# Attention and mixture of experts: the softmax's division moved to a layout with tokens in the free dimension, products at every fourth unit, the shift's parts on Pool

### What does this kernel compute?

```python
def reference(...):                       # x is 2 x 1024 x 128, 16 heads of 8
    mod = (_silu(L0_c) @ L0_wmod).reshape(L0_c.shape[0], 6, 1, -1)
    sa, ca, ga, sb, cb, gb = (mod[:, 0], mod[:, 1], mod[:, 2], mod[:, 3], mod[:, 4], mod[:, 5])
    ga = (2 * (ga >= 0) - 1) * jnp.maximum(jnp.abs(ga), 0.25)
    gb = (2 * (gb >= 0) - 1) * jnp.maximum(jnp.abs(gb), 0.25)
    h = _layernorm(x, axis=-1) * (1 + ca) + sa
    x = x + ga * attention(h)
    h = _layernorm(x, axis=-1) * (1 + cb) + sb
    x = x + gb * ffn(h)
    return x

def attention(x):
    q = (x @ Wq.T + bq).reshape(B, T, H, D)
    k = (x @ Wk.T + bk).reshape(B, T, H, D)
    v = (x @ Wv.T + bv).reshape(B, T, H, D)
    q = apply_rope(q)
    k = apply_rope(k)
    scores = jnp.einsum('bthd,bshd->bhts', q, k) / np.sqrt(D).astype(x.dtype)
    attn = jax.nn.softmax(scores, axis=-1)
    out = jnp.einsum('bhts,bshd->bthd', attn, v).reshape(B, T, C)
    return out @ Wo.T + bo

def ffn(x):                               # 16 experts, 4 chosen, all 16 computed and weighed
    probs = jax.nn.softmax(x @ router_w + router_b, axis=-1)
    topw, topi = jax.lax.top_k(probs, 4)
    topw = topw / jnp.sum(topw, axis=-1, keepdims=True)
    ...
        hmid = jax.nn.gelu(x @ w1e + b1e, approximate=False)
        return (acc + (hmid @ w2e + b2e) * ce[:, None], None)
```

### What was edited?

The sums stay with tokens in the free dimension. The values matrices get eight columns of ones instead of one (`D:2 * D`), so that eight rows of `bank_o` hold the denominator, once for each of the head's eight rows of sums. After each step the SyncE queue copies the sums of four heads from `oT` to `attnT` and their denominators to a new tile `den`, in eight DMAs (`bring_sums`). Once the four steps of a block are in, VectorE takes the reciprocal of the whole 128 x 512 tile (`invert_sums`) and Pool multiplies (`divide_block`); for the last block this covers the first three groups of heads, and the last group goes the old way over `turn_sums`, `divide` and `turn_attention`. The turning of the sums in each step, of the attention of blocks 0 to 2, and the copies behind it are gone.

Products stand behind units 13, 17, 21, 25, 29 and, of the step before, 1, 4 and 8, the same in every step. SKEW goes from 6 to 7. The two parts of the shift are made on Pool (`split_shift`), and VectorE turns them after one more maximum. Pool stages the values two steps ahead of the weights that it cuts.

```diff
@@ -43,7 +43,7 @@
 RING = 24
 NBUF = 3
 EB = 3
-SKEW = 6
+SKEW = 7
 Q_ROWS = (slice(0, 5, 2), slice(1, 4, 2), slice(5, 6))
...
@@ -55,19 +55,17 @@
-PV_AT = ({13: 0, 16: 1, 19: 2, 22: 3, 28: 4, 31: 5}, {14: 0, 17: 1, 20: 2, 23: 3, 26: 4, 29: 5},
-         {15: 0, 18: 1, 21: 2, 24: 3, 27: 4, 30: 5})
-PV_BEFORE = ({1: 6, 4: 7}, {2: 6, 5: 7}, {0: 6, 3: 7})
-SUMS_AT = (10, 8, 9)
-OUT_AFTER = 6
+PV_AT = {13: 0, 17: 1, 21: 2, 25: 3, 29: 4}
+PV_BEFORE = {1: 5, 4: 6, 8: 7}
+OUT_AFTER = 10
 WS = 4
-CHAIN_IN = {22: (("turn", 0), ("turn", 1)), 23: (("turn", 2),), 25: (("out", 0),), 26: (("out", 1),), 28: (("out", 2),)}
-LAST_ORDER = {0: (("before", 6),), 1: (("before", 7),), 2: (("turn", 0),), 3: (("turn", 1),), 4: (("sums", 0), ("route", 0)),
-              5: (("turn", 2),), 6: (("products", 0), ("route", 1)), 7: (("products", 1),), 8: (("route", 2),),
-              9: (("products", 2),), 10: (("products", 3),), 13: (("products", 4),), 14: (("products", 5),)}
+CHAIN_IN = {24: 0, 27: 1, 28: 2}
+LAST_ORDER = {0: (("before", 5),), 1: (("before", 6),), 2: (("before", 7),), 3: (("turn", 0),), 4: (("turn", 1),),
+              5: (("route", 0),), 6: (("products", 0), ("turn", 2)), 7: (("route", 1),), 8: (("products", 1),), 9: (("route", 2),),
+              10: (("products", 2),), 11: (("products", 3),), 13: (("products", 4),), 14: (("products", 5),)}
 SUMS_PAIR = 3
 ROUTE_PAIR = 10
...
@@ -150,7 +148,8 @@
         shift_parts = [sb(f"shift_parts{i}", [P, NSHIFT, MAXU], BF16) for i in range(NBUF)]
         shift_T = [sb(f"shift_T{i}", [P, NSHIFT * MAXU], BF16) for i in range(NBUF)]
         rden = sb("rden", [P, BT * HG])
-        attn = sb("attn", [P, NT, C])
+        den = sb("den", [P, NBLK, TB])
+        attn = sb("attn", [P, BT, C])
         rw_sb = sb("rw_sb", [P, E])
         rb_sb = sb("rb_sb", [P, E])
...
@@ -355,19 +358,8 @@
-        def by_steps(eng, first, count, body):
...
+        SUMS = 2 * HG * 16
...
@@ -433,6 +425,17 @@
                 low = half * HALF + SROW
                 sp.dma_start(Qs[p][low:low + NSHIFT, :, :].rearrange("p h t -> p (h t)"),
                              shift_rows[p, :, :, :].rearrange("e r t -> e (r t)")).then_inc(shift_in[p], 16)
+
+        def bring_sums(sp, n):
+
+
+
+            block, low = n // NG, n % NG * HG * D
+            sp.wait_ge(oT_ok, n + 1)
+            for hh in range(HG):
+                place = slice(low + hh * D, low + (hh + 1) * D)
+                sp.dma_start(attnT[place, block, :], oT[hh * VW:hh * VW + D, :]).then_inc(sums_in, 16)
+                sp.dma_start(den[place, block, :], oT[hh * VW + D:hh * VW + 2 * D, :]).then_inc(sums_in, 16)
         def load_raw(sp, e):
...
@@ -572,16 +575,12 @@
             bring_shift(sp, 1, 1)
             store_cut(sp, 0)
             load_raw(sp, 1)
-            with sp.Fori(0, LOOPS) as i:
-                for k in range(1, 1 + NBUF):
-                    stage(sp, i * NBUF + (k + 2), (k + 2) % NBUF)
-                    bring_shift(sp, i * NBUF + (k + 1), (k + 1) % NBUF)
-                    store_cut(sp, i * NBUF + k)
-                    load_raw(sp, i * NBUF + (k + 1))
-            stage(sp, NSTEP - 1, (NSTEP - 1) % NBUF)
-            bring_shift(sp, NSTEP - 2, (NSTEP - 2) % NBUF)
-            store_cut(sp, NSTEP - 3)
-            load_raw(sp, NSTEP - 2)
+            for n in range(1, NSTEP - 2):
+                stage(sp, n + 2, (n + 2) % NBUF)
+                bring_sums(sp, n - 1)
+                bring_shift(sp, n + 1, (n + 1) % NBUF)
+                store_cut(sp, n)
+                load_raw(sp, n + 1)
             store_cut(sp, NSTEP - 2)
             load_raw(sp, NSTEP - 1)
...
@@ -594,8 +593,10 @@
             sp.wait_ge(score_mm, (NSTEP - 2) * UNITS)
             load_weights(sp, 2, 2, 0)
             load_weights(sp, 3, 3, 0)
+            bring_sums(sp, NSTEP - 3)
             bring_shift(sp, NSTEP - 1, (NSTEP - 1) % NBUF)
             store_cut(sp, NSTEP - 1)
+            bring_sums(sp, NSTEP - 2)
             sp.wait_ge(combT_ok, 1)
             store_comb(sp, 0, 0, KT)
...
@@ -668,7 +670,7 @@
                 low_parts(k)
             pool.wait_ge(zeroed, N_ZEROED)
             for p in range(NBUF):
-                pool.memset(Vs[p][:, :, :, D:D + 1], 1.0).then_inc(vones_ok, 1)
+                pool.memset(Vs[p][:, :, :, D:2 * D], 1.0).then_inc(vones_ok, 1)
             pool.wait_ge(vones_ok, NBUF)
             def stage_v(b, m, p):
...
@@ -680,16 +682,28 @@
                                    bv_sb[:, heads].rearrange("p (h d) -> p h d", h=HG).unsqueeze(1)
                                    .broadcast_to([P, KT, HG, D]), ALU.add).then_inc(v_staged, 1)
-            def stage_cut(b, m, p):
-
-                stage_v(b, m, p)
-                cut_weights(pool, m)
+            def divide_block(n, rows):
+
+                pool.wait_ge(inverse_ok, n + 1)
+                pool.tensor_tensor(attnT[0:rows, n, :], attnT[0:rows, n, :], den[0:rows, n, :], ALU.mult).then_inc(divided, 1)
+
+            def split_shift(m):
+
+                q = m % NBUF
+                pool.wait_ge(max_ok, (m + 1) * MAXU)
+                pool.tensor_tensor(shift_parts[q][:, 0, :], neg_max[q][:, :], ones_w[:, 0:MAXU], ALU.mult).then_inc(shift_hi, 1)
+                pool.wait_ge(shift_hi, m + 1)
+                pool.tensor_tensor(shift_parts[q][:, 1, :], neg_max[q][:, :], shift_parts[q][:, 0, :],
+                                   ALU.subtract).then_inc(shift_lo, 1)
             pool.wait_ge(in_v, 16 * N_V)
-            for b in range(B):
-                pool.wait_ge(v_ok, 2 * (b + 1))
-                if b == 1:
-
+            pool.wait_ge(v_ok, 2)
+            for m in range(NBUF - 1):
+                stage_v(0, m, m)
+            split_shift(0)
+            for m in range(NSTEP):
+                if m == 2 * NG - NBUF + 1:
+                    pool.wait_ge(v_ok, 2 * B)
                     pool.wait_ge(mod_ok, N_MOD)
                     pool.wait_ge(in_consts, 16 * N_CONST)
                     for c in range(B):
...
@@ -701,7 +715,14 @@
                         r = slice(c * KT, (c + 1) * KT)
                         pool.tensor_tensor(x_sb[:, r, :], x_sb[:, r, :],
                                            bo_g[:, c, :].unsqueeze(1).broadcast_to([P, KT, C]), ALU.add).then_inc(xbias_ok, 1)
-                by_steps(pool, b * 2 * NG, 2 * NG, lambda m, p, b=b: stage_cut(b, m, p))
+                later = m + NBUF - 1
+                if later < NSTEP:
+                    stage_v(later // (2 * NG), later, later % NBUF)
+                cut_weights(pool, m)
+                if m + 1 < NSTEP:
+                    split_shift(m + 1)
+                if m > NG and m % NG == 2:
+                    divide_block(m // NG - 1, P)
             pool.wait_ge(in_late, 16 * N_LATE)
...
@@ -710,6 +731,8 @@
             for n in range(NBLK):
+                if n == NBLK - 1:
+                    divide_block(n, (NG - 1) * HG * D)
                 pool.wait_ge(eps2, n + 1)
                 r = slice(n * BT, (n + 1) * BT)
                 pool.tensor_tensor(rstd[:, r], veps[:, r], neg_half[:, r], ALU.pow).then_inc(rstd2, 1)
...
@@ -814,6 +837,7 @@
                     if not summed and u >= OUT_AFTER:
                         summed = True
                         act.wait_ge(pv_mm, n * KT)
+                        wait(act, sums_in, SUMS * (n - 1))
                         act.copy(oT[:, :], bank_o[:, :]).then_inc(oT_ok, 1)
             def last_act_step(n):
...
@@ -829,14 +853,17 @@
                                    scale=float(D) ** -0.5).then_inc(exp_ok, 2)
                     if j == SUMS_PAIR:
                         act.wait_ge(pv_mm, n * KT)
+                        act.wait_ge(sums_in, SUMS * (n - 1))
                         act.copy(oT[:, :], bank_o[:, :]).then_inc(oT_ok, 1)
                     if j == ROUTE_PAIR:
                         route_exp(0)
             def out_projection(n):
-                act.wait_ge(a_tr, n + 1)
-                act.copy(attnT[:, n, :], bank_w[n]).then_inc(aT_ok, 1)
+
+                low = (NG - 1) * HG * D
+                act.wait_ge(a_tr, 1)
+                act.copy(attnT[low:, n, :], bank_w[n][low:, :]).then_inc(aT_ok, 1)
             def modulate_h2(n):
...
@@ -887,6 +914,7 @@
                 gelus(p, k, k, p, n)
                 if k == 0:
                     act.wait_ge(pv_mm, NSTEP * KT)
+                    act.wait_ge(sums_in, SUMS * (NSTEP - 1))
                     act.copy(oT[:, :], bank_o[:, :]).then_inc(oT_ok, 1)
                     out_projection(NBLK - 1)
                 if k == 4:
...
@@ -1015,40 +1043,37 @@
             def turn_shift(m, q):
-                dve.wait_ge(max_ok, (m + 1) * MAXU)
-                dve.tensor_copy(shift_parts[q][:, 0, :], neg_max[q][:, :]).then_inc(shift_hi, 1)
-                dve.wait_ge(shift_hi, m + 1)
-                dve.tensor_tensor(shift_parts[q][:, 1, :], neg_max[q][:, :], shift_parts[q][:, 0, :],
```

(97 more changed lines are left out.)

### What did one profiled run look like?

One profiled execution on the slowest core, in us unless ns is written; L12 is line 12 of the kernel. 1 busy time (PEld: TensorE's weight loads), 2 busy tenths in 40 slices (PEclk: granted clock), 3 DMA queues, 4 the chain that ended last, 5 costly groups with the idle time before them and its releaser, 6 DMA issues.

```text
span 612.0 us, 9869 instructions
## 1 busy us (share of the span) xinstructions
PE 553.2 (90%) x3099; PEld 254.7 (42%) x3099; DVE 539.4 (88%) x820; ACT 462.6 (76%) x815; POOL 97.1 (16%) x135
## 2 busy tenths in 40 slices
PE   4775899799999999999999999988899999999996
PEld 3342122122222222122222223435676788888884
DVE  7699889979999999899999995669794999999996
ACT  1531578578888888788888884677875899999995
POOL 2661220210222062102210231100000000000000
PEclk9877599799999998899999988899998999999999
DMA  6389041232343124213431343013244544545322
GB/s 196 81 195 303 19 105 54 54 91 46 76 104 99 51 63 107 81 38 92 106 92 47 72 150 130 0 29 122 70 68 142 186 143 128 165 135 162 99 87 69
DMA packets 52952, 62.11 MB, mean 101 GB/s; under 512 B 7276, under 2 KB 34684, under 8 KB 52904
## 3 DMA queue, kind: packets, MB, share of 16 engines
q1 hardware_dynamic: 50456, 58.37, 35.1%
q10 hardware_dynamic: 2448, 3.15, 1.4%
HBM read 45.46 MB, written 15.99 MB: 100 GB/s over the span
## 4 chain that ended last, share of the span: by engine, by line
PE 45%; DVE 38%; ACT 9%; issue 3%; DMA 2%; POOL 1%; SPq 1%; ACTq 0%; DVEq 0%; POOLq 0%
DVE neg_max L1013 18%; PE bank_o L1307 17%; DVE g_sb L1193 11%; PE bank_e L1294 9%; PE bank_m L1284 6%; ACT g_hi L883 5%; DVE g_lo L1201 5%; PE bank_m L1253 2%; ACT prob L810 2%; DMA cb<-comb_rows 1%; PE bank_m L1452 1%; PE bank_e L1465 1%; PE bank_e L1462 1%; PE bank_m L1453 1%; PE bank_m L1454 1%
## 5 line engine op out<-in xcount | busy, mean ns | idle before, releaser
L1013 DVE TENSOR_REDUCE neg_max<-bank_m 128x1 f32<-128x1024 f32 x256 | 295.7, 1213 | 20.4 <-PE bank_m L1284 19.4
L810 ACT ACTIVATE prob<-bank_e 128x512 f32<-128x512 f32 x480 | 251.0, 605 | 76.7 <-PE bank_e L1294 76.0
L1284 PE MATMUL bank_m<-Ks,Qs 48*128 48x512 bf16 x512 | 141.9, 414 | 24.7 <-DVE neg_max L1013 22.2
L1294 PE MATMUL bank_e<-Qs,Ks 50*128 50x512 bf16 x480 | 146.5, 402 | 5.3 <-ACT prob L810 4.4
L1307 PE MATMUL bank_o<-prob,Vs 128*32 128x512 f32 x1024 | 142.2, 629 | 1.8 <-ACT prob L810 1.3
L1294 PEld LDWEIGHTS bank_e<-Qs,Ks 50*128 50x128 bf16 x480 | 36.9, 95 | 155.3 <-ACT prob L810 133.6
L1193 DVE TENSOR_TENSOR g_sb<-g_sb,cb 128x512 f32<-128x512 f32 x128 | 83.2, 691 | 13.8 <-ACT g_sb L874 7.1
L883 ACT CAST g_hi<-g_sb 128x512 fp32r<-128x512 f32 x128 | 78.4, 623 | 19.4 <-DVE g_sb L1193 13.7
L874 ACT ACTIVATE g_sb<-bank_m,bias 128x512 f32<-128x512 f32 x128 | 85.8, 688 | 5.9 <-PE bank_m L1454 5.9
L1201 DVE TENSOR_TENSOR g_lo<-g_sb,g_hi 128x512 fp32r<-128x512 f32 x128 | 83.1, 690 | 5.8 <-ACT g_hi L883 0.7
L482 POOL TENSOR_TENSOR high_w<-raw_w,ones_w 128x256 fp32r<-128x256 f32 x32 | 20.0, 626 | 257.5 <-DMA raw_w<-in_w 257.5
(11 more groups left out here) (161 smaller groups left out, 460.9 us busy)
## 6 DMA issues: line engine op xcount, KB each, us to landing
cb<-comb_rows SPq DMA_DIRECT2D x64, 256.0 KB, 3.3
Qs<-q_rows SPq DMA_DIRECT2D x32, 192.0 KB, 4.1
Ks<-k_rows SPq DMA_DIRECT2D x31, 192.0 KB, 4.5
raw_w<-in_w SPq DMA_DIRECT2D x32, 128.0 KB, 2.4
high_rows<-high_w SPq DMA_DIRECT2D x16, 256.0 KB, 2.1
low_rows<-low_w SPq DMA_DIRECT2D x16, 256.0 KB, 2.5
w_hi<-high_rows SPq DMA_DIRECT2D x16, 256.0 KB, 2.7
w_lo<-low_rows SPq DMA_DIRECT2D x16, 256.0 KB, 3.0
```

The source lines that it names most:

```text
L810: act.activation(prob[:, at:at + wide, :], bank_e[:, bank * TB:(bank + wide) * TB].rearrange("p (a t) -> p a t", t=TB), ACT.Exp, scale=flo ...
L1013: dve.tensor_reduce(neg_max[q][:, r:r + 1], bank_m[r % 2][:, :], AX.X, ALU.max, negate=True).then_inc(max_ok, 1)
L1284: mm = pe.matmul(bank_m[r % 2][:, half * TB:(half + 1) * TB], Qs[q][rows, hh, t * P:(t + 1) * P], Ks[q][rows, hh, :], start=True, stop=True)
L1294: pe.matmul(bank_e[:, bank * TB:(bank + 1) * TB], Ks[p][rows, hh, at * P:(at + 1) * P], Qs[p][rows, hh, :], start=True, stop=True).then_in ...
```

### What were the times without the change?

| what | before |
|---|---|
| time, median of 3 | 612.78 us (609.28 to 617.03) |
| profiled execution: its time, its span | 614.09 us, 612.0 us |
| granted TensorE clock, mean over the span | 0.942 |
| busy: TensorE, VectorE, ScalarE, Pool | 553.2, 539.4, 462.6, 97.1 us |
| first and last turn of the shift (L1024) | 59.2 us, 373.8 us |
| one Exp of 128 x 512 (L810) | 605 ns mean, 480 of them |
| smallest operation of Pool (L491, 128 x 2) | 474 ns mean |
| chain that ended last | PE 45%, DVE 38%, ACT 9% |

### Did it help?

The edit cost 2.9% of the run time.

| what | before | after |
|---|---|---|
| time, median | 611.03 us (4 runs) | 626.92 us (4 runs, 625.91 to 631.06) |
| ratio to before, 95% interval | | 1.0286 [1.0242, 1.033] |
| profiled execution: its time, its span | 614.09, 612.0 us | 625.91, 624.1 us |
| granted TensorE clock, mean over the span | 0.942 | 0.946 |
| busy: TensorE, VectorE, ScalarE, Pool | 553.2, 539.4, 462.6, 97.1 us | 549.2, 539.6, 461.2, 109.4 us |

The kernel became slower by 2.9% by the ratio with its interval (the two medians alone give 2.6%). The 12.1 us between the two profiled spans lie at two places: 8.7 us in the 15 steps and 3.1 us in the last step; the experts take the same time to a tenth. VectorE's busy time did not fall at all: what it lost in small operations it got back in long ones.

What follows compares the result with a forecast made beforehand. The prediction took VectorE's list, 20 us, to set each attention step. Its terms were 6 + 8 + 4 - 10 - 1 = 7 us gained, with the last step even; it forecast 605.5 us, range 596 to 615.

Steps and rivals of the forecast that it cites:

- short VectorE operations that go: Steps of attention: the two shift parts leave VectorE in 15 steps, 6 us, and the division in 14 steps, 8 us.
- waits that shrink: Steps of attention: 0.25 us less of VectorE's wait for TensorE per step, 4 us gained.
- three long reciprocals: Inside the stage that VectorE bounds: three reciprocals of 512 elements per partition, about 3.3 us each, 10 us lost.
- 1 us at the start: First shift of the attention steps: its wait, which nothing hides, makes it 1 us later.
- the last step as even: Last step: the fourth reciprocal and its wait for eight transfers lose about what the missing turns give, about 2 us.
- a second bound: Clean stretch of attention: TensorE, like VectorE, is busy about 19 of 20 us, but VectorE has the longer list.
- Products placed evenly leave more room: Steps of attention: evenly placed products leave more room between them, taking 0.25 us of wait per step away, 4 us.
- its risk: Last step: the fourth reciprocal and its transfers hold VectorE through it, so that routing comes 6 us late.
- Pool's parts fit behind one more maximum: Steps of attention: Pool's two small operations should just fit behind one VectorE maximum of 1.15 us.
- The strongest way to the other side: Routing 6 us late, eight more issues making each step wait 1 us: about 625 us; slower by over 2%, chance 0.05.

### Why was the prediction wrong?

The prediction was 605.5 us (596 to 615), faster by 1%; measured were 626.92 us, slower by 2.9%. The direction was wrong. It had counted 18 us of gain in the steps of attention (14 us for short VectorE operations that go, 4 us for waits that shrink), 10 us of loss by three long reciprocals, 1 us at the start, and the last step as even.

**The main cause of the slowdown is the long reciprocals.** With each cut from 512 columns to 16, which leaves out most of the division, and all else changed, the kernel took 611.42 us, 1.0014 times the kernel before: 15.5 us less than with them. Three stand in steps of attention and each made its step about 3 us longer (23.05 us against 20.20 with the short one); in the profiled executions the 15 steps were 10.3 us longer with them, 8.8 us of it in these three, and the last step 4.0 us by the fourth. The prediction had the price of one right: from 165 ns for 2 elements and 227 for 12 it took 3.3 us, and 3.34 us were measured. The Trainium skill, "VectorE: DVE Perf Modes", section "First, the fixed hardware budget", says that reciprocal is made by an iterative divide with a repeat count of 8. The trace agrees in so far as one took 3.34 us against 0.69 us for a subtraction of 128 x 512 on the same engine. Before, four reciprocals of 16 elements per partition served a block; the new layout holds each denominator eight times, so that one block needs 512 elements per partition instead of 64.

**What a long reciprocal does to the other engines was put at nothing.** During each of the three TensorE sat idle for 2.2 to 2.8 us, since VectorE emptied none of the two banks of maximum tiles. Behind two of them the granted clock then fell to 0.50 for several us, and a step that takes 20.20 us took 23.69. With the short reciprocals the clock was 1.00 in every step from the third on. In three kernels with long reciprocals and calls behind every fourth unit, every fall of the clock from the third step on began at or behind a reciprocal (four of nine times); that the idle time brings it on is what this order suggests.

**The step that failed is that what is taken from VectorE comes out of the step.** The prediction held VectorE for the engine with the longer list and counted 18 us for it, and none came. At full clock a plain step took 19.7, 20.2 or 20.5 us before and 20.2, 20.6 or 21.4 us after, with VectorE busy 18.9 us of it instead of 19.3. With the two parts of the shift given back to VectorE and all else changed, plain steps were 20.20, 20.67 and 21.40 us and the ratio 1.028 against 1.0286: the shift's parts on Pool gave nothing. Busy shares of 19.0 and 19.4 us in 20 for TensorE and VectorE had said that a second bound lay right behind the first; the prediction named it and then did not put it into the sum.

**"Products placed evenly leave more room" was wrong in sign, and it hid what the shorter lists were worth.** Products are TensorE's multiplications of the Exp's results by the values, in calls of 1 us; the change put them behind every fourth unit of scores instead of every third. There are three banks for scores. With three units between two calls TensorE fills all three behind a call and can go on to the next; with four it must first wait for a whole Exp: 0.61 us of ScalarE in a round of 2.61 us. This was tested: with the calls put back behind every third unit, plain steps at full clock fell from 20.2 to 21.4 us to 19.1 and 19.6 us, and a version with them at the same units in each step gave 19.3 to 20.0 us, so that the distance counts and the place in the rotation hardly. The kernel before has its calls at the same units as the first of the two versions, and its steps there took 19.7 and 20.2 us. So the lists that the change shortened, on VectorE and TensorE together, gave 0.6 us in a plain step, half of the 1.2 us that the sum had, and the wider distance between the calls took more than that away.

**What the distance costs in all is less than the steps say, as the clock gives most of it back.** With calls behind every third unit the kernel took 620.88 us, and 607.38 us with the short reciprocals besides, 0.995 times the kernel before: 4 to 6 us less than with calls behind every fourth, not the 15 us that twelve plain steps by 1.3 us would make. With the closer calls the granted clock fell in all five steps that have 12 units without products, to 0.79 to 0.91 over the step, and one such plain step took 22.6 us where the others at full clock took 19.1 and 19.6; with calls behind every fourth, whose stretch without products is five units long, it stayed at 1.00 in most. That this stretch brings the clock down is what the order of events suggests (TensorE is least busy in it, and the clock fell inside it, in the kernel before as well), but it was not tested by itself.

**"The last step even" was mis-sized by 3 us, and for the reason that the prediction named as its risk.** From the last turn of the shift to the routing weights it took 33.5 us before and 36.7 us after. VectorE waited 6.0 us for the eight transfers and 3.3 us over the reciprocal ahead of the modulation that the router needs. With the short reciprocal and the same wait the stretch took 32.6 us, so the wait alone was made up for and the reciprocal's length was not. With the long reciprocal moved behind the routing the stretch took 29.4 us and the kernel 623.21 us, 1.0171 times the kernel before instead of 1.0286.

**Right were** the price of the reciprocal, that Pool's parts fit behind one more maximum (in a plain step the turn began 0.8 us after the second part was done; only the very last turn, with no maximum ahead of it, waited 0.6 us for Pool), and that eight more transfers per step would not hold up the next shift. Only the last shift left late, 1.7 us behind its turn instead of 0.2, with eight copies ahead of it on the queue, and the chain of waits does not pass through it. The first turn of the shift came 0.3 us later and not 1. The strongest way to the other side, 625 us, hit the time within 2 us by luck: the shift delayed no step, and the last step lost 3.1 us and not 6.

### What carries over to other kernels?

Where two engines are both busy over 90% of a stage, work taken from one is worth only the distance to the other; find the chain that sets the step once the first is relieved, and count the gain up to that only. Between two long matmul calls place at most as many units as there are banks to hold their results: here the fourth unit on three banks put a full Exp into each round. A long operation on the engine that empties TensorE's banks costs more than its length if TensorE then stands still: look at the granted clock behind it. A reciprocal cost by elements per partition here, so a layout that holds each denominator several times in the free dimension's full width multiplies the dearest operation of VectorE; divide in the narrow layout, or put the reciprocal where VectorE idles and nothing waits behind it.

### What was not expected of the hardware?

- A reciprocal of 512 elements per partition took 3.34 us on 128 and on 96 partitions, 6.2 ns for each element above the two that took 165 ns; a subtraction or product of the same size took 0.69 us. Pool's product of 128 x 512 took 1.28 us.
- Pool's operations of 128 x 16 took 0.22 us each, where the smallest of Pool's in the kernel before (128 x 2) had a mean of 0.474 us. VectorE took 0.175 us for the same work.
- The closer calls had the lower clock: about 0.85 over every third step with products behind every third unit, 1.00 in most with every fourth, although TensorE was busy 17.8 to 18.9 us of a full-clock step in the one and 18.6 to 19.2 in the other. The one looked at closely went from 1.00 to 0.50 (2.4 to 1.2 GHz) and lasted some 6 us. The Trainium skill, "TensorE: Matmul & The Clock Gate", section "Part 1: The HAM clock gate", says that a gate passes half or all of the pulses by how busy the array has been lately; the trace agrees in so far as TensorE was busy 1.41 of the 2 us ahead of a fall, 1.18 of 2 in the kernel before, and 0.00 of 2 a little ahead of the fall behind a long reciprocal.
- An issue of one of the `oT` copies took 0.62 to 0.69 us on the SyncE queue, so eight held it for 5.3 us in each step; in the last step the eighth landed 1.97 us after its issue began.
